# A state-space block's scan over two states at a time, with the carried state in column 0

## The diff under test

A slot's two units become one: one scan runs over the 1024 elements of both, one product follows in the same slot, and buffers are counted in pairs (2 pairs of `hs`, 4 of products). Since a scan over both units can take only one initial value, it starts from zero, and the carried state comes in through column 0: ScalarE sets column 0 of dt to a large value so that the decay there is zero, and GpSimd sets column 0 of u to one and puts the decayed old state plus the first input into column 0 of B (`carry_in`), once for each group. The last columns of both units are kept by one ScalarE copy. Input projections of x and z go to the two fill banks in turn, in slots next to each other, and the convolution follows its fill by three slots where it followed by two. The gate's first result stays in PSUM. The skip path's normalised input plus input, made by GpSimd in an addition of its own, is made by the ScalarE operation that normalises, with a gain of one more.

```diff
-RING = 4
-PRODS = 8
+RING = 2
+PRODS = 4
...
+RESET = 1e33
+TINY = 1e-30
...
-X_LOAD, X_STATS, X_RSTD, X_QUANT, X_TRANS, X_EVAC, X_FFN, X_RES, X_RSTD2, X_NORM2, X_SUM, X_STORE, X_TRANS2, X_EVAC2 = (
-    AHEAD + i for i in (0, 2, 3, 4, 8, 9, 10, 13, 14, 15, 16, 17, 16, 17))
+X_LOAD, X_STATS, X_RSTD, X_QUANT, X_TRANS, X_EVAC, X_FFN, X_RES, X_RSTD2, X_NORM2, X_STORE, X_TRANS2, X_EVAC2 = (
+    AHEAD + i for i in (0, 2, 3, 4, 8, 9, 10, 13, 14, 15, 16, 16, 17))
...
-IN_SLOT = [28, 31, 34, 37, 40, 43, 46, 49, 30, 33, 36, 39, 42, 45, 48, 51]
+IN_SLOT = [28, 31, 34, 37, 40, 43, 46, 49, 29, 32, 35, 38, 41, 44, 47, 50]
...
-SUMS = [(-3, -2), (-1,), (), (0, 1, 2, 3), (4, 5, 6), (7, 8), (9, 10), (11, 12)]
+SUMS = [(-2,), (-1,), (), (0, 1), (2,), (3,), (4,), (5,)]
...
-        prod = sb("prod", [P, PRODS, BT])
+        prod = sb("prod", [P, PRODS, 2, BT])
+        first_decay = sb("first_decay", [P, NS])
+        kept_state = sb("kept_state", [P, NS])
+        scaled_b = sb("scaled_b", [P, NS])
+        first_b = sb("first_b", [P, NS])
...
-        hs = ctx.enter_context(nc.psum_tensor("hs", [P, RING, BT], f32))
+        hs = ctx.enter_context(nc.psum_tensor("hs", [P, RING, 2, BT], f32))
...
+        def in_bank(kind, c):
+
+            return xb if (kind == "x") == (c % 2 == 0) else pre.bank
...
+            def carry_in(g):
+
+                b, k = divmod(g, CH)
+                u0 = u[:, k % 2, 0:1]
+                if k == 0:
+                    for q in range(PAIRS):
+                        pool.wait_ge(b_loaded[q], (b + 1) * 16)
+                    wait(pool, state_in_b, g)
+                    pool.tensor_scalar(first_b[:, :], b_all[:, :, 0], 1.0, None, ALU.mult).then_inc(first_b_kept, 1)
+                pool.wait_ge(first_decay_ready, g + 1)
+                wait(pool, state_kept, (b - B_SZ) * SLOTS + (k + 1) * PAIRS)
+                wait(pool, state_in_b, g)
+                pool.tensor_tensor(kept_state[:, :], first_decay[:, :], states[:, b % B_SZ, k * NS:(k + 1) * NS],
+                                   ALU.mult).then_inc(state_decayed, 1)
+                pool.wait_ge(u_ready, g + 1)
+                pool.wait_ge(first_b_kept, b + 1)
+                pool.tensor_scalar(scaled_b[:, :], first_b[:, :], u0, None, ALU.mult).then_inc(first_b_scaled, 1)
+                pool.wait_ge(first_b_scaled, g + 1)
+                pool.memset(u0, 1.0).then_inc(first_u_set, 1)
+                pool.wait_ge(state_decayed, g + 1)
+                wait(pool, bx_ready, g * PAIRS)
+                pool.tensor_tensor(b_all[:, :, 0], scaled_b[:, :], kept_state[:, :], ALU.add).then_inc(state_in_b, 1)
+
             def next_pair(b, m):
 
                 k, q = divmod((m + 1) % SLOTS, PAIRS)
                 n2 = b * SLOTS + m + 1
                 if q == 0:
-                    pool.wait_ge(u_ready, b * CH + (m + 1) // PAIRS + 1)
-                if k == 0:
-                    pool.wait_ge(b_loaded[q], (b + 1 + (m + 1) // SLOTS) * 16)
-                wait(pool, scanned, 2 * n2 - 2)
+                    carry_in(b * CH + (m + 1) // PAIRS)
+                    pool.wait_ge(first_u_set, b * CH + (m + 1) // PAIRS + 1)
+                    pool.wait_ge(state_in_b, b * CH + (m + 1) // PAIRS + 1)
+                wait(pool, scanned, n2 - 1)
                 pool.tensor_tensor(bx[:, (m + 1) % 2, :, :],
                                    u[:, k % 2, :].rearrange("p (o t) -> p o t", o=1).to_broadcast((P, 2, BT)),
                                    b_all[:, 2 * q:2 * q + 2, :], ALU.mult).then_inc(bx_ready, 1)
@@ -473,11 +518,7 @@
                         .then_inc(mid.pool, 1)
                     pool.tensor_tensor(mid.shift_rms[:, :], mid.minus_mean[:, :], mid.rrms[:, :], ALU.mult)\
                         .then_inc(mid.pool, 1)
-                j = tile_starting(m, X_SUM, PRE_STEP)
-                if j is not None:
-                    t = nb * TILES + j
-                    pool.wait_ge(mid.act, t * 2 + NORMED2)
-                    pool.tensor_add(pre.l[:, :], pre.l[:, :], mid.x[:, :]).then_inc(mid.pool, 1)
+                    pool.tensor_scalar(mid.gain[:, :], mid.rstd[:, :], 1.0, None, ALU.add).then_inc(mid.pool, 1)
...
+                if scan and q == 4 and k < CH - 1:
+                    add_dt(b * CH + k + 1, (k + 1) % 2)
                 if scan and q == 5 and k < CH - 1:
-                    add_dt(b * CH + k + 1, (k + 1) % 2)
-                if scan and q == 6 and k < CH - 1:
                     make_u(b * CH + k + 1, (k + 1) % 2, xc(par, k + 1))
...
+                n = b * SLOTS + m + 1
                 if q == 0:
-                    act.wait_ge(dt_ready, b * CH + (m + 1) // PAIRS + 1)
+                    act.wait_ge(reset_set, b * CH + (m + 1) // PAIRS + 1)
+                wait(act, prod_ready, n - RING + 1)
+                if keep:
+                    before, pair = divmod(m + 1 - RING, SLOTS)
+                    act.activation(states[:, (par + before) % B_SZ, 2 * pair:2 * pair + 2], hs[:, n % RING, :, BT - 1],
+                                   ACT.Copy).then_inc(state_kept, 1)
+                    act.wait_ge(state_kept, n - RING + 1)
                 for h in range(2):
-                    n = b * UNITS + 2 * m + 2 + h
-                    bank = (2 * m + 2 + h) % RING
-                    wait(act, prod_ready, n - RING + 1)
-                    if keep:
-                        before, col = divmod(2 * m + 2 + h - RING, UNITS)
-                        act.activation(states[:, (par + before) % B_SZ, col:col + 1], hs[:, bank, BT - 1:BT], ACT.Copy)\
-                            .then_inc(state_kept, 1)
-                        act.wait_ge(state_kept, n - RING + 1)
-                    act.activation(hs[:, bank, :], dt[:, k % 2, :], ACT.Exp,
+                    act.activation(hs[:, n % RING, h, :], dt[:, k % 2, :], ACT.Exp,
                                    scale=neg_a[:, k, 2 * q + h:2 * q + h + 1]).then_inc(decay_ready, 1)
+
+            def first_column(g):
+
+                k = g % CH
+                act.wait_ge(dt_ready, g + 1)
+                wait(act, state_decayed, g)
+                act.activation(first_decay[:, :], neg_a[:, k, :], ACT.Exp, scale=dt[:, k % 2, 0:1])\
+                    .then_inc(first_decay_ready, 1)
+                act.wait_ge(first_decay_ready, g + 1)
+                act.wait_ge(u_ready, g + 1)
+                act.activation(dt[:, k % 2, 0:1], reset[:, :], ACT.Copy).then_inc(reset_set, 1)
...
-                    act.activation(pre.l[:, :], mid.x[:, :], ACT.Identity, scale=mid.rstd[:, :],
+                    act.activation(pre.l[:, :], mid.x[:, :], ACT.Identity, scale=mid.gain[:, :],
...
-                        act.activation(conv_in[:, DCONV - 1:], xb[:, :], ACT.Copy).then_inc(tail_act, 1)
+                        act.activation(conv_in[:, DCONV - 1:], bank[:, :], ACT.Copy).then_inc(tail_act, 1)
...
-                        act.activation(zs[par % 2][:, c, :], pre.bank[:, :], ACT.Copy).then_inc(z_evacuated, 1)
+                        act.activation(zs[par % 2][:, c, :], in_bank("z", c)[:, :], ACT.Copy).then_inc(z_evacuated, 1)
...
             def slot(b, par, m, scan, pre_on, ahead_on, post_on):
+                k, q = divmod(m, PAIRS)
+                if pre_on and m == SLOTS - 1:
+                    first_column((b + 1) * CH)
                 if scan and m < SLOTS - 1 or pre_on and m == SLOTS - 1:
                     next_decays(b, par, m, scan and (m > 0 or post_on))
-                k, q = divmod(m, PAIRS)
                 if scan and k < CH - 1:
-                    for step in {2: (1, 2), 3: (3,), 4: (4,)}.get(q, ()):
+                    for step in {1: (1, 2), 2: (3,), 3: (4,)}.get(q, ()):
                         softplus_step(b, k + 1, step)
+                    if q == 6:
+                        first_column(b * CH + k + 1)
...
-                _, kind, c = others[i - 1]
+                _, kind, c = fill
+                if kind == "x":
+                    wait(pe, z_evacuated, nb * CH + c)
+                elif kind == "z" and c:
+                    wait(pe, conv_dve, (nb * CH + c) * CONV_STEPS)
+                elif kind == "z":
+                    pe.wait_ge(xnT_ready, (nb + 1) * TILES)
+                else:
+                    tiles = [f for f in fills if f[1] not in "xz"]
+                    i = tiles.index(fill)
+                    if i == 0:
+                        wait(pe, conv_dve, nb * CH * CONV_STEPS)
+                    else:
+                        _, before, j = tiles[i - 1]
+                        t = nb * TILES + j
+                        s, value = {"trans": (pre.qT_ready, t + 1), "ffn": (mid.dve, t * MID_DVE + RESIDUAL2),
+                                    "trans2": (xnT_ready, t + 1)}[before]
+                        pe.wait_ge(s, value)
...
-                    wait(pe, gate_dve, (b * CH + k) * 2 - 1)
-                pe.wait_ge(prod_ready, b * UNITS + unit + 1)
```

(120 more changed lines are left out.)

12 lines of the change are left out of this document (5 added, 7 removed).

## The computation

```python
x = x + 0.5 * ffn(layernorm(x), weight, bias)        # blocks of 32 on an FP6 grid, 512 x 512 weights
x = x + mamba(layernorm(x), ...)
x = x + 0.5 * ffn(layernorm(x), weight, bias)

# mamba: D_INNER 1024, D_STATE 16, D_CONV 4
xn = rmsnorm(x, norm_w)
x_proj, z = split(xn @ W_in)
xc = silu(causal_depthwise_conv(x_proj, conv_w) + conv_b)
ssm_params = xc @ W_x                                # dt_raw, Bp (16), Cp (16)
dt = softplus(dt_raw * w_dt + b_dt)
A_bar = exp(dt[..., None] * A)                       # A = -exp(A_log)
Bx = dt[..., None] * Bp[:, :, None, :] * xc[..., None]
h = a * h + bx;  y = sum(h * c)                      # along the tokens, for each channel and state
y = (y + xc * D_param) * silu(z)
out = y @ W_out + residual + x
```

## Baseline

| | before |
|---|---|
| median of 3 runs | 4972.11 us (4971.06 to 4974.14) |
| profiled execution: time, span | 4974.49 us, 4972.5 us |
| granted TensorE clock, mean | 0.919 |
| VectorE busy | 4663.7 us (94%) |
| TensorE busy | 4108.3 us (83%) |
| GpSimd busy | 3400.8 us (68%) |
| ScalarE busy | 3016.4 us (61%) |

### Its profile

One profiled execution on the slowest core, in us unless ns is written; L12 is line 12 of the kernel. 1 busy time (PEld: TensorE's weight loads), 2 busy tenths in 40 slices (PEclk: granted clock), 3 DMA queues, 4 the chain that ended last, 5 costly groups with the idle time before them and its releaser, 6 DMA issues.

```text
span 4972.5 us, 40264 instructions
## 1 busy us (share of the span) xinstructions
PE 4108.3 (83%) x9232; PEld 1714.9 (34%) x9232; DVE 4663.7 (94%) x5744; ACT 3016.4 (61%) x6355; POOL 3400.8 (68%) x2536
## 2 busy tenths in 40 slices
PE   4788897978879788897978879798897978879776
PEld 2233333423334333333423334343333423334232
DVE  3599999999999999999999999999999999999995
ACT  1566666666666666666666666566666666666652
POOL 2476767677685776867667685776867667686674
PEclk8899999989989899998989989899998999989899
DMA  2302012121201212012121201212012121211200
GB/s 59 104 28 94 26 52 74 39 90 32 94 28 41 87 36 94 26 40 88 38 90 32 88 29 45 88 34 96 26 35 91 38 90 32 84 35 43 75 17 13
DMA packets 123358, 279.96 MB, mean 56 GB/s; under 512 B 20576, under 2 KB 20576, under 8 KB 123120
## 3 DMA queue, kind: packets, MB, share of 16 engines
q1 hardware_dynamic: 123120, 277.41, 17.0%
HBM read 242.72 MB, written 34.64 MB: 56 GB/s over the span
## 4 chain that ended last, share of the span: by engine, by line
PE 42%; DVE 34%; issue 14%; POOL 5%; ACT 4%; DMA 0%; DVEq 0%; SPq 0%; POOLq 0%; ACTq 0%
DVE hs L999 18%; PE ys L717 16%; PE post_bank L688 11%; PE xb L688 8%; PE pre_bank L688 7%; DVE prod L972 6%; POOL bx L443 3%; DVE pre_q L842 1%; DVE post_q L842 1%; DVE xb L894 1%; DVE mid_stats L847 1%; DVE w_in L857 1%; DVE pre_amax L832 1%; DVE zs L955 1%; ACT hs L574 1%
## 5 line engine op out<-in xcount | busy, mean ns | idle before, releaser
L443 POOL TENSOR_TENSOR bx<-u,b_all 128x1024 f32<-128x1024 f32 x1024 | 2427.2, 2370 | 1269.3 <-DVE hs L999 1257.8
L999 DVE TENSOR_TENSOR_SCAN hs<-hs,states,bx 128x512 f32<-128x512 f32 x2048 | 2612.5, 1276 | 18.5 <-ACT hs L574 17.2
L717 PE MATMUL ys<-prod,ident 128*128 128x512 f32 x4096 | 2068.3, 641 | 512.9 <-DVE prod L972 196.7
L574 ACT ACTIVATE hs<-dt,neg_a 128x512 f32<-128x512 f32 x2048 | 1416.1, 692 | 66.4 <-DVE dt L910 0.3
L972 DVE TENSOR_TENSOR prod<-hs,c_all 128x512 f32<-128x512 f32 x2048 | 1372.1, 670 | 0.0
L717 PEld LDWEIGHTS ys<-prod,ident 128*128 128x128 f32 x4096 | 788.5, 203 | 1647.6 <-issue 766.7
L571 ACT ACTIVATE states<-hs 128x1 f32<-128x1 f32 x2044 | 343.8, 168 | 1575.3 <-DVE prod L972 1568.8
L688 PE MATMUL post_bank<-ffn_wT,post_qT 128*128 128x512 f32 x512 | 314.9, 772 | 207.2 <-ACT post_qT L529 207.2
L688 PE MATMUL xb<-xnT,w_in 128*128 128x512 f32 x1024 | 463.7, 596 | 7.0 <-DVE xc_shared L894 3.7
L688 PE MATMUL post_bank<-w_out,zs 128*128 128x512 f32 x1024 | 460.2, 593 | 3.9 <-DVE post_x L857 1.6
L688 PE MATMUL pre_bank<-xnT,w_in 128*128 128x512 f32 x1024 | 460.5, 592 | 0.0
(11 more groups left out here) (105 smaller groups left out, 3350.4 us busy)
## 6 DMA issues: line engine op xcount, KB each, us to landing
w_in<-in_L_attn_W_in SPq DMA_DIRECT2D x256, 256.0 KB, 2.7
b_all<-params_d SPq DMA_DIRECT2D x128, 512.0 KB, 5.3
c_all<-params_d SPq DMA_DIRECT2D x128, 512.0 KB, 3.9
pre_x<-in_L_attn_x SPq DMA_DIRECT2D x64, 256.0 KB, 2.8
skip_d<-pre_l SPq DMA_DIRECT2D x64, 256.0 KB, 2.0
post_x<-skip_d SPq DMA_DIRECT2D x64, 256.0 KB, 2.8
out_dram<-post_x SPq DMA_DIRECT2D x64, 256.0 KB, 2.3
dt_raw<-params_d SPq DMA_DIRECT2D x16, 256.0 KB, 3.4
```

The costliest lines, as they stand in the source:

```text
L443: pool.tensor_tensor(bx[:, (m + 1) % 2, :, :], u[:, k % 2, :].rearrange("p (o t) -> p o t", o=1).to_broadcast((P, 2, BT)), b_all[:, 2 * q: ...
L574: act.activation(hs[:, bank, :], dt[:, k % 2, :], ACT.Exp, scale=neg_a[:, k, 2 * q + h:2 * q + h + 1]).then_inc(decay_ready, 1)
L717: pe.matmul(ys[:, :], ident[:, :], prod[:, unit % PRODS, :], start=i == 0, stop=i == NS - 1)\
L999: dve.tensor_tensor_scan(hs[:, unit % RING, :], hs[:, unit % RING, :], bx[:, m % 2, h, :], states[:, par, k * NS + i:k * NS + i + 1], ALU. ...
```

## Timing with the edit

New time over old: 0.9779, so faster.

| | before | after |
|---|---|---|
| median beside each other | 4972.01 us (4971.06 to 4974.14) | 4863.16 us (4857.78 to 4866.84) |
| ratio | 1 | 0.9779, 95% interval 0.9765 to 0.9793 |
| VectorE busy | 4663.7 us (94%) | 4446.5 us (91%) |
| TensorE busy, mean clock | 4108.3 us (83%), 0.919 | 4014.5 us (83%), 0.92 |
| GpSimd, ScalarE busy | 3400.8, 3016.4 us | 3416.6, 2859.9 us |

The kernel is 108.9 us faster. VectorE's busy time fell by 217.2 us and the span of the profiled execution by 110.3 us, so 106.9 us of new VectorE idle time stand against the saving.

What follows compares the result with a forecast made beforehand. VectorE was taken to bound the kernel, with TensorE nearly even in 134 of a block's 293 us. Gains of 166 and 47 us less 15 summed to -198, about 4774; predicted 4770 us, 8 in 10 between 4640 and 4890.

Steps and rivals of the forecast that it cites:

- the fixed part of a scan and of a product: VectorE's scans and products: about 129 ns fixed per instruction, so 0.26 us saved a slot, 264 us in 1024 slots.
- the gate up to 44: Gate's multiplication on VectorE: from 1015 to 670 ns with one operand in PSUM, at most 44 us for 128.
- the saving counts in full where TensorE has room: In the 54% of a block where TensorE has room, VectorE's saving counts: 0.54 x 308 = 166 us.
- TensorE's full stretch: 134 of a block's 293 us: a third of 142 us, 47 us, through alternating banks and wider conv spacing.
- the direct product and the wait for all loads of B: Products directly after their scan, and a block's first pair needing all eight loads of B: perhaps 15 us lost.
- strongest way to a slower kernel: Two pair buffers: ScalarE, held up, stalls the scan 0.4 us a slot more than saved; about 5080 us; slower 0.09.

## Review

### Why the prediction was right in direction and range, and 93 us too low

The gain is VectorE's: with one scan and one product of 1024 elements in place of two of each, its busy time fell by 217.2 us. The main cause of the smaller gain, 108.9 us, is that the rest of the kernel did not get faster with it, and 106.9 us came back as idle time, in three places:

- In 28 of a block's 64 slots (27 to 54) TensorE sets the time. Its work there takes 132.7 us a block before and 132.6 after, so the stretch fell by 2.4 us only (135.0 to 132.6), though VectorE's work in it fell by 5.7. This is 52.1 us of the new idle time. With seven sixteenths of the sum matmuls left out in those slots alone, they fell to 123.8 us, the scan's wait for decays from 114.6 to 23.3, and the kernel from 4863.2 to 4739.2 us.
- At the end of each block (slots 55 to 63) the first bx of the next block now waits for the last of eight loads of B: 39.2 us. With the state carried in for the first four pairs of B ahead of the others, the kernel took 4822.3 us, 40.8 less, part of that at the start.
- Ahead of the first scan: 17.7 us, of which 10.6 are the same wait for loads.

In slots 0 to 26, where TensorE has room, the change gave 118.3 us over the 16 blocks.

Point by point, against a forecast of 4770 us:

- The forecast took the fixed part of a scan and of a product at 129 ns each, so that a slot saves 0.26 us and 1024 slots 264, and gave the gate up to 44. This is the step that was mis-sized. The 129 ns came from durations, and independent neighbours overlap by 0.08 to 0.09 us. From start to start a product's fixed part is 2 x 0.59 - 1.14 = 0.04 us, a scan's 2 x 1.19 - 2.20 = 0.18 us: 0.22 in a slot, 225 us in 1024. From that go 0.12 us in each of the 443 slots where the product follows its own scan, 53 us, and as much in each of the 388 further places where a side instruction now stands directly behind the one that it depends on, 47 us, which the forecast did not have. A slot without side work fell from 3.56 to 3.46 us only, one with one side instruction between scan and product from 4.15 to 3.91. The side instructions became 57 us shorter in sum, 33 of it the gate; what shortened the others was not tried. This gives 225 - 53 - 47 + 57 = 182 us. VectorE's time outside waits (its busy time and the 0.03 us behind a producer) fell by 188; the forecast had 308.
- The forecast held that the saving counts in full where TensorE has room, and credited 0.54 x 308 = 166 us to it. The mechanism was right and the size too large: slots 0 to 26 gave 118.3 us (8.1 a block in the middle blocks, 3.7 of it from side instructions that became shorter). The last slots of a block had little to give; without the wait for loads they fell from 38.3 to 38.0 us. The first block gained nothing in slots 0 to 26 (114.5 to 114.9 us): it has no work of a block before it to stand between scan and product, and 15 of its 27 products follow their scan directly, against 9 in a middle block; its side instructions there also took 4.1 us longer, for a reason that stays open. The forecast also took a block as 293 us where it takes 298.9, which moves this term by 4 us.
- The forecast gave TensorE's full stretch a third of the saving, 47 us, through the alternating banks and the wider spacing of the convolution. The stretch gave 37.9 us. The third was a guess, and that it came near is in part luck: what the stretch could give was the 2.3 us a block for which TensorE had stood still, which the forecast did not look at. The new order alone, put into the kernel before, took most of that gap away (2.3 to 0.6 us), but TensorE then waited in other slots, and the kernel was 12 us slower (4985.0 us). With the longer scans these other gaps are not there. That both parts are needed is read from the traces, and was not tried by itself.
- For the direct product and the wait for all loads of B the forecast took off 15 us together. Far too little: VectorE waited 46.2 us for bx in 16 places, 10.6 of it at the start, and the direct product's 53 us are in the first point.
- Not foreseen: the start. The first scan came 17.8 us later. 10.6 of it is the wait for bx, and it came 11.6 us earlier when the state was carried in in two parts. The new order alone, in the kernel before, made it 4.2 us later. With the input projections halved in both kernels the first scans are 10.7 us apart (177.1 and 187.8 us), about the wait for bx; so the rest hangs on the fills, which run there with no scan beside them. Which wait among them makes it was not tried.
- The forecast's strongest way to a slower kernel was that ScalarE, with only two pair buffers, stalls the scan by 0.4 us a slot more than is saved, to 5080 us. (0.4 us in each of 1024 slots would be 410 us; the 108 us up to 5080 are 0.1 a slot.) A stall came, 114.6 us of waiting for decays, but it did not make the kernel slower, and the buffers are not its main source: with the same buffers it was 26.3 us with the input projections halved and 23.3 us with part of the sums left out.

The Trainium skill, Vector Engine (DVE) Microarchitecture Reference, section "Measured stream behaviour on trn2", gives about 75 ns of fixed cost per instruction after queue overlap, measured there on integer streams. The trace agrees on there being an overlap, of 0.08 to 0.09 us; the starts measured here give 0.04 us for the product and 0.18 us for the scan, which go before the page's figure.

The Trainium skill, Perfetto Trace Analysis, section "Identifying the Most-Contended Engine", says to optimise the engine with the highest occupancy first, and that the matmuls' busy share is not a good measure of how close TensorE is to its limit. The first is borne out: VectorE was at 94%, and less work on it made the kernel 108.9 us faster. The second no run here tests; what hid TensorE's limit here was the mean over stages, 83% of the whole against 132.7 of 135.0 us in slots 27 to 54.

### What to carry to other kernels

When two instructions become one, take the saving from start to start of neighbours in the timeline, not from durations, and look for every consumer that now stands directly behind its producer, in the work around the two as well. Cut the profile into the stages of one period and ask in each which engine has no gap: a mean of 83% hid 28 slots of 64 in which TensorE was the limit, and the wait that the trace named there (ScalarE's decays) was two steps away from it. A step that gathers many inputs (here eight loads) for a small operation puts the last of them in front of the first use; 40.8 us came back when it was done in two parts.

### What the runs showed of the hardware

A VectorE instruction that reads the result of the one directly ahead of it started 0.03 us after that one's end, where independent neighbours started 0.08 to 0.09 us before it. In the kernel after this is so in 443 slots for the product behind its scan and in 524 places of the side work; beside a scan of 2.3 us it is small, and over the 443 products it is 53 us. The scan's fixed part (0.18 us from start to start) was four times the product's (0.04). A multiplication on VectorE with both operands in SBUF took 0.68 us beside an idle GpSimd and 1.55 us in the mean (up to 2.24) where it started during a GpSimd product; with one operand in PSUM it took 0.69 us either way.
